# A graph network's first layer: 384 table rows for 250 edges, bond parts on GpSimd, node features by partition

**Profiler page.** How to read it: one execution, slowest core, us unless ns; L and a number is a source line. 1 busy time by engine, 2 the same in 40 slices (tenths; PEclk the granted TensorE clock), 3 DMA queues, 4 the chain that set the end, 5 groups by cost and what they waited for, 6 DMA issues and landing times. The chain is left out here.

```text
span 1903.0 us, 39792 instructions
## 1 busy us (share of the span) xinstructions
PE 1637.4 (86%) x11550; PEld 1315.3 (69%) x11551; DVE 1412.5 (74%) x1644; ACT 1099.2 (58%) x1632; POOL 610.6 (32%) x507
## 2 busy tenths in 40 slices
PE   4377877778799999999999869999999999999774
PEld 3144544445799999999999846666666666666574
DVE  4256565656899999999999647777777776767784
ACT  4011111112699999999999536666666665656551
POOL 0211111111000000000000068888888888887000
PEclk9988787888899999999999879999999999999655
DMA  8588788877000000000000044444444444433000
GB/s 243 131 177 173 170 173 171 173 170 175 7 1 0 0 0 0 0 0 0 0 0 0 1 93 102 92 91 101 92 95 97 99 92 93 95 89 77 1 0 9
DMA packets 194475, 146.73 MB, mean 77 GB/s; under 512 B 154303, under 2 KB 177135, under 8 KB 194440
## 3 DMA queue, kind: packets, MB, share of 16 engines
q1 hardware_dynamic: 106208, 97.20, 21.3%
q0 software_dynamic: 26928, 27.77, 7.7%
q10 hardware_dynamic: 61304, 21.35, 5.1%
HBM read 123.63 MB, written 22.09 MB: 77 GB/s over the span
## 5 line engine op out<-in xcount | busy, mean ns | idle before, releaser
L1122 PE MATMUL src_sums_ps<-src_place,src_masked 125*128 125x400 f32 x3200 | 582.1, 344 | 5.7 <-DVE src_place L1083 5.7
L1122 PEld LDWEIGHTS src_sums_ps<-src_place,src_masked 125*128 125x128 f32 x3200 | 581.7, 188 | 6.5 <-DVE src_masked L1076 6.4
L1366 POOL DMA_INDIRECT node_rows_m<-hidden_table,src_id_m x400 | 524.5, 1311 | 122.1 <-issue 114.8
L1387 DVE TENSOR_SCALAR pick_m<-index_m,consts_sb 128x1000 fp32r<-128x1000 int16 x550 | 431.7, 836 | 177.4 <-PE gather_ps_m L1518 165.0
L1518 PE MATMUL gather_ps_m<-pick_m,pair_parts 128*128 128x500 f32 x1300 | 390.9, 416 | 9.0 <-DVE pick_m L1387 9.0
L812 DVE SCALAR_TENSOR_TENSOR product_m<-near_m,consts_sb,spread_ps_m 128x1000 f32<-128x1000 uint8 x200 | 247.5, 1255 | 190.6 <-PE spread_ps_m L866 153.0
L1044 ACT ACTIVATE src_place<-node_iota,src_quarter_col 125x800 fp32r<-125x800 int16 x300 | 287.9, 960 | 53.7 <-PE src_sums_ps L1122 53.6
L1083 DVE TENSOR_SCALAR src_place<-node_iota,src_quarter_col 125x800 fp32r<-125x800 int16 x500 | 298.8, 631 | 10.1 <-PE src_sums_ps L1122 2.7
L1518 PEld LDWEIGHTS gather_ps_m<-pick_m,pair_parts 128*128 128x128 f32 x1300 | 224.6, 191 | 96.6 <-issue 46.6
L1050 ACT ACTIVATE src_place<-src_place 125x800 fp32r<-125x800 f32 x300 | 247.5, 857 | 0.0
L1076 DVE TENSOR_TENSOR src_masked<-src_parts,src_quarter_mask 125x2048 fp32r<-125x2048 f32 x100 | 228.5, 2285 | 0.1
(11 more groups left out here) (140 smaller groups left out, 1486.1 us busy)
## 6 DMA issues: line engine op xcount, KB each, us to landing
table_rows_m<-edge_table ACTq DMA_DIRECT2D x400, 32.0 KB, 3.5
table_rows_m<-edge_table SPq DMA_DIRECT2D x400, 32.0 KB, 3.3
bonds_m<-bond_parts_dram SPq DMA_DIRECT2D x50, 250.0 KB, 3.5
near_m<-near_table SPq DMA_DIRECT2D x50, 250.0 KB, 4.2
index_m<-row_table SPq DMA_DIRECT2D x50, 250.0 KB
bond_m<-bond_parts_dram SPq DMA_DIRECT2D x100, 125.0 KB
bond_m<-bond_parts_dram SPq DMA_DIRECT2D x200, 62.5 KB
mask_m<-half_table SPq DMA_DIRECT2D x100, 125.0 KB, 3.0
```

The source lines that it names most:

```text
L1122: last = nc.tensor.matmul(sums_ps[:, a, b, 0:HALF_QUARTER], masked[:, slot, t, 2 * a:2 * a + 2, :].rearrange("p q c -> p (q c)"), place[:, ...
L1366: pool.indirect_dma_start(node_rows[:, slot, t, :], None, hidden_table, bass.IndirectOffsetOnAxis(src_id[:, at:at + 1], 0)).then_inc(rows_ ...
L1387: nc.vector.tensor_scalar(pick[:, pick_slot(h), :], index[:, slot, :], node_id[:, h:h + 1], None, ALU.is_equal).then_inc(pick_ready, 1)
```

**Starting point.**

| what | before |
|---|---|
| median of three executions | 1904.16 us (1901.69 to 1905.3) |
| the profiled execution, time / span | 1904.56 us / 1903.0 us |
| TensorE, VectorE, ScalarE, GpSimd busy over the span | 86%, 74%, 58%, 32% |
| span 150 to 300 us (messages): VectorE / TensorE busy | 89.02 / 116.60 us of 150 |
| same stretch: granted TensorE clock, DMA share, GB/s | 0.83, 0.80, 171 |
| one product (VectorE, 128x1000), mean | 1255 ns, 200 of them |
| all DMA packets; of them under 512 bytes | 194475; 154303 |

**Computes.**

```python
# layer 0
edge_mats = (edge_attr_16 @ kernel + bias).reshape(e, 32, 32)     # one 32x32 matrix per edge
neighbors = x[dst]                                                # column 1 of the pair index is dst
transformed = einsum('eij,ej->ei', edge_mats, neighbors)
x = layernorm(x + segment_sum(transformed, src))
# layer 1
m = relu(concat(x[src], edge_attr_16) @ W1.T + b1)
z = segment_sum(m, dst) / max(count, 1)
x = layernorm(x + relu(z @ W2.T + b2))
```

**Modification.** A piece is now 250 edges (four per turn, it was eight of 125) with 384 table rows in three chunks (it was 256 in two), so that there are three spreads, products and turns per 1000 edges. All row loads are issued by SyncE. The transposed result goes into the bank of the turn, and TensorE waits for its copy before that bank is written again. GpSimd makes the high part too, and issues the next chunk's load before it stores the parts. The node features come from an array laid out by partition and padded on the host, in one load, and their padding is no longer cleared on the chip. In the diff two small parts are left out: the renamed argument in the signature, and the same in the host's dictionary, where `x_nodes` is reshaped to tiles and transposed to partition, tile, feature.

```diff
--- before.py
+++ after.py
@@ -43,9 +43,9 @@
 QUARTERS = 4
 WINDOW_NODES = NODE_TILE // SPLIT
 SPAN = BANK - WINDOW_NODES
-PIECE = EDGE_TILE
+PIECE = 2 * EDGE_TILE
 PIECES = SUPER // PIECE
-CLOSE_CHUNKS = 2
+CLOSE_CHUNKS = 3
 CLOSE_ROWS = CLOSE_CHUNKS * 128
 BONDS_AT = (48, 64, 0, 96)
 EARLY_SUPERS = 8
@@ -265,21 +265,19 @@
                 sp.dma_start(by_segment(bond_parts_dram[0:BOND, 0:EARLY]), early_high[:, :].bitcast(F32)).then_inc(early_stored, 16)
                 sp.dma_start(by_segment(bond_parts_dram[BOND:, 0:EARLY]), early_low[:, :].bitcast(F32)).then_inc(early_stored, 16)
                 sp.dma_start(node_iota[:, :], node_row.partition_broadcast(EDGE_TILE)).then_inc(nodes_loaded, 16)
-                sp.wait_ge(cleared, 1)
-                sp.dma_start(node_feats[:, 0:FULL, :], x[0:FULL * NODE_TILE, :].rearrange("(h p) d -> p h d", p=NODE_TILE)).then_inc(nodes_loaded, 16)
-                sp.dma_start(node_feats[0:TAIL, FULL, :], x[FULL * NODE_TILE:N, :]).then_inc(nodes_loaded, 16)
+                sp.dma_start(node_feats[:, :, :], x_nodes).then_inc(nodes_loaded, 16)
                 sp.wait_ge(halves_ready, 2)
                 for side in range(2):
                     for half in range(HALVES):
                         sp.dma_start(by_prep(half_table[side, half, :]), halves[:, side, half, :]).then_inc(rows_stored, 16)
                 sp.wait_ge(early_stored, 32)
                 sp.wait_ge(rows_stored, 16 * (3 + 2 * HALVES))
-                sp.wait_ge(nodes_loaded, 48)
+                sp.wait_ge(nodes_loaded, 32)
 
             @block.gpsimd
             def _(pool):
 
-                for t in (node_feats[:, FULL:TABLE_TILES, :], w1_node_parts[:, :, :].bitcast(F32), w1_edge_parts[:, :].bitcast(F32), zeros[:, :]):
+                for t in (w1_node_parts[:, :, :].bitcast(F32), w1_edge_parts[:, :].bitcast(F32), zeros[:, :]):
                     last = nc.gpsimd.memset(t, 0.0)
                 last.then_inc(cleared, 1)
                 pool.wait_ge(early_split, 1)
@@ -766,8 +764,6 @@
 
             return isinstance(s, int) and s < n
 
-        SYNC_PIECES, SCALAR_PIECES = range(PIECES // 2), range(PIECES // 2, PIECES)
-
         def load_rows(engine, queue, s, slot, pieces):
 
             _, first_rows = nc.values_load_multi_w_load_instructions(
@@ -799,7 +795,7 @@
                 if not early(s, TABLE_SLOTS):
                     sp.wait_ge(turned_done, s * CLOSE_CHUNKS - (TABLE_SLOTS - 1) * CLOSE_CHUNKS)
                     sp.sem_inc(slot_free, 1)
-                load_rows(sp, mybir.EngineType.SP, s, slot, SYNC_PIECES)
+                load_rows(sp, mybir.EngineType.SP, s, slot, range(PIECES))
 
             fourfold_loop(sp, body, first=EARLY_SUPERS // TABLE_SLOTS)
 
@@ -819,9 +815,7 @@
 
             return (turned_ps, send_ps)[slot % 2]
 
-        def send_bank(slot):
-
-            return spread_ps[:, SUPER_GROUPS * CLOSE_CHUNKS + slot % 2, :]
+        send_bank = turn_bank
 
         def scalar_close(act):
             def copy_turned(s, slot):
@@ -834,26 +828,12 @@
                 nc.scalar.activation(messages[:, bass.ds(s * SUPER_TILES, SUPER_TILES), :].rearrange("p (w j) d -> p j w d", j=2),
                                      send_bank(slot)[0:EDGE_TILE, 0:SUPER_TILES * D].rearrange("p (j w d) -> p j w d", j=2, d=D), ACT.Copy).then_inc(send_copied, 1)
 
-            def split_bonds(s, slot):
-
-                count = s // CHUNK_SUPERS if isinstance(s, int) else (s - slot) // CHUNK_SUPERS
-                if slot == 1:
-                    act.wait_ge(chunk_loaded, count * 16 + 16)
-                    wait(act, chunk_stored, count * 32)
-                    nc.scalar.activation(chunk_high[:, :], chunk_whole[:, :], ACT.Copy).then_inc(high_done, 1)
-
             def body(s, slot):
                 if not early(s, 2):
                     copy_sent(s - 2, slot)
                 if not early(s, 1):
                     copy_turned(s - 1, slot - 1)
-                if not (isinstance(s, int) and (s < 1 or s - 1 + TABLE_SLOTS >= SUPERS)):
-                    load_rows(act, mybir.EngineType.Activation, s - 1 + TABLE_SLOTS, (slot - 1) % TABLE_SLOTS, SCALAR_PIECES)
-                if not (isinstance(s, int) and s >= BOND_CHUNKS * CHUNK_SUPERS):
-                    split_bonds(s, slot)
-
-            for s in range(TABLE_SLOTS):
-                load_rows(act, mybir.EngineType.Activation, s, s, SCALAR_PIECES)
+
             fourfold_loop(act, body, last=EARLY_SUPERS // TABLE_SLOTS)
             copy_sent(SUPERS - 2, 0)
             copy_turned(SUPERS - 1, 1)
@@ -869,12 +849,9 @@
 
             def turn(s, slot, c):
                 to = turn_bank(slot)[:, 0:SUPER_GROUPS * EDGE_TILE]
-                for j in range(2):
-                    for w in range(GROUP_TILES):
-                        q = w * 2 + j
-                        last = nc.tensor.matmul(to[w * D:(w + 1) * D, j * PIECE:(j + 1) * PIECE], table_rows[:, slot, q, c, :],
-                                                product[:, slot % 2, c, q * PIECE:(q + 1) * PIECE],
-                                                start=c == 0 and j == 0, stop=c == CLOSE_CHUNKS - 1, skip_group_check=True)
+                for w in range(PIECES):
+                    last = nc.tensor.matmul(to[w * D:(w + 1) * D, :], table_rows[:, slot, w, c, :], product[:, slot % 2, c, w * PIECE:(w + 1) * PIECE],
+                                            start=c == 0, stop=c == CLOSE_CHUNKS - 1, skip_group_check=True)
                 last.then_inc(turned_done, 1)
 
             def send(s, slot):
@@ -896,6 +873,8 @@
                         before = (slot - 1) % TABLE_SLOTS
                         if c == 0:
                             pe.wait_ge(table_loaded[before], rounds(s - 1, before) * 16 * PIECES)
+                            if not early(s, 3):
+                                pe.wait_ge(send_copied, s - 2)
                         turn(s - 1, before, c)
 
             pe.wait_ge(ones_set, 2)
@@ -903,6 +882,7 @@
             send(SUPERS - 2, 0)
             last_slot = (SUPERS - 1) % TABLE_SLOTS
             pe.wait_ge(table_loaded[last_slot], rounds(SUPERS - 1, last_slot) * 16 * PIECES)
+            pe.wait_ge(send_copied, SUPERS - 2)
             for c in range(CLOSE_CHUNKS):
                 pe.wait_ge(product_done, (SUPERS - 1) * CLOSE_CHUNKS + c + 1)
                 turn(SUPERS - 1, last_slot, c)
@@ -919,22 +899,28 @@
                 start = EARLY_SUPERS * SUPER + i * CHUNK
                 pool.dma_start(chunk_whole[:, :], by_segment(bond_rows[:, bass.ds(start, CHUNK)])).then_inc(chunk_loaded, 16)
 
-            def split(i):
+            def split(i, more):
                 start = EARLY_SUPERS * SUPER + i * CHUNK
+                pool.wait_ge(chunk_loaded, i * 16 + 16)
+                wait(pool, chunk_stored, i * 32)
+                pool.sem_inc(chunk_free, 1)
+                nc.gpsimd.tensor_copy(chunk_high[:, :], chunk_whole[:, :]).then_inc(high_done, 1)
                 pool.wait_ge(high_done, i + 1)
                 nc.gpsimd.tensor_tensor(chunk_low[:, :], chunk_whole[:, :], chunk_high[:, :], ALU.subtract).then_inc(low_done, 1)
                 pool.wait_ge(low_done, i + 1)
                 pool.sem_inc(chunk_ready, 1)
+                if more:
+                    load(i + 1)
                 for part, of in ((bond_parts_dram[0:BOND, :], chunk_high), (bond_parts_dram[BOND:, :], chunk_low)):
                     pool.dma_start(by_segment(part[:, bass.ds(start, CHUNK)]), of[:, :].bitcast(F32)).then_inc(chunk_stored, 16)
-                pool.wait_ge(chunk_stored, i * 32 + 32)
-                pool.sem_inc(chunk_free, 1)
 
             load(0)
-            split(0)
-            with pool.Fori(1, BOND_CHUNKS) as i:
-                load(i)
-                split(i)
+            pool.wait_ge(ones_set, 2)
+            split(0, True)
+            with pool.Fori(1, BOND_CHUNKS - 1) as i:
+                split(i, True)
+            split(BOND_CHUNKS - 1, False)
+            pool.wait_ge(chunk_stored, 32 * BOND_CHUNKS)
 
         far_sync, far_vector, far_scalar, far_tensor, far_pool = far
 
@@ -1766,6 +1752,9 @@
     x_tiles[:x.shape[0]] = x
     x_tiles = x_tiles.reshape(-1, groups, NODE_TILE, D).transpose(1, 3, 0, 2).reshape(groups * D, -1, NODE_TILE)
 
+    x_nodes = np.zeros((-(-nodes // (HALVES * NODE_TILE)) * HALVES * NODE_TILE, D), np.float32)
+    x_nodes[:x.shape[0]] = x
+
     def full(block, at=0):
 
         rows = np.zeros((128, block.reshape(block.shape[0], -1).shape[1]), np.float32)
@@ -1799,7 +1788,7 @@
     arrays = laid_out(**inputs)
     nc = bacc.Bacc("TRN2", target_bir_lowering=False, num_devices=1)
     args = {n: nc.dram_tensor(n, v.shape, mybir.dt.from_np(v.dtype), kind="ExternalInput").ap() for n, v in arrays.items()}
-    out = nc.dram_tensor("out", arrays["x"].shape, F32, kind="ExternalOutput").ap()
+    out = nc.dram_tensor("out", inputs["x"].shape, F32, kind="ExternalOutput").ap()
```

(6 more changed lines are left out.)

**Effect.** The kernel needs nearly the same time, 0.4% less.

| what | before | after |
|---|---|---|
| median of eight executions each | 1905.06 us | 1897.62 us (1895.41 to 1899.11) |
| ratio, 95% interval | | 0.996 (0.9949 to 0.9971) |
| the profiled execution, time / span | 1904.56 / 1903.0 us | 1895.41 / 1893.8 us |
| message stage opens (GpSimd clears the bonds) | 67.87 us | 70.12 us |
| first product | 81.06 us | 82.96 us |

The account below looks back on a forecast made before the run. The prediction took a serial chain of bond chunks over DMA latencies as the old bound and the third product as the new one. 1904 us, minus 20 in the message stage and 15 in the opening, made about 1870, eight in ten between 1854 and 1888.

Parts of the forecast that it names:

- What bounded the old message stage: Message stage: one serial chain over DMA latencies (bond load, rounding, subtraction, stores), not VectorE or TensorE, sets 4.01 us a turn.
- estimate of 12 us for a round of the reworked chain: GpSimd's bond chunks: about 7 us of store latency plus some 5 of copy, subtraction and issue, for four turns.
- SyncE's single queue and DMA would suffice: Row loads: 192 instead of 256 KB a turn give DMA room; four SyncE issues of about 0.5 us fit into 3.8.
- the rework as the cure: Message stage: rounding on GpSimd and loading before the stores takes the chain off the path; ScalarE never waits for bonds again.
- The turn of 3.8 us: Message stage: with a third product as the new bound, 380 us for 100 turns instead of 400.6, minus 20 us.
- the discount of 0.1 us for each wider turn: TensorE in the message stage: the wider turn products save perhaps 0.1 us each.
- The 3.86 us that the prediction got before the discount: TensorE's turn: the free-running 2.64 us plus 1.22 us for a third spread and turn.
- The opening, minus 15 us: Before the message stage: one contiguous node feature load ends SyncE's 19.93 us hang; the stage opens near 52 instead of 67.9.
- The rest of the kernel, taken as unchanged: Behind the last product: the forecast's sum has no term for this stretch.

**Why the prediction was wrong.**

**The main cause.** The kernel won 7.4 us because its message stage, freed of the bound that held it, runs straight into the third chunk that the same change gave it, and because the opening gained nothing. The old loop of 4.01 us a turn waited for a serial chain of bond chunks (load, round on ScalarE, subtract, store, next load). Reworking that chain alone in the old kernel, with two chunks per 1000 edges, gave 3.60 us a turn and 1867.76 us. With 384 rows for 250 edges, hence three spreads, products and turns, the loop runs at 3.86 us, and the whole is 1897.62 us. With the third chunk left uncomputed, the changed kernel took 1862.55 us.

The forecast had the third chunk in it, so that isn't why it was too high. It promised 35 us, and the two profiled executions are 9.2 us apart. Of the 25.8 us between, 16.9 lie in the opening (1.9 us later instead of 15 earlier), 5.2 in the message stage (14.8 us won instead of 20) and 3.7 behind it (where nothing was forecast).

**What bounded the old message stage: right.** The prediction named the serial chain, not an engine, and the new chain alone confirmed it with 35 us. Its estimate of 12 us for a round of the reworked chain was high: in the changed kernel one round took 10.2 us, from one load's issue at 199.45 us to the next at 209.66. That SyncE's single queue and DMA would suffice held too: row loads land in 2.2 us (median) where they took 3.3 to 3.5.

**What the rework is worth inside the change: not seen.** The prediction told the rework as the cure. In the changed kernel the old chain does as well: put back there, it left the turn at 3.86 us and the kernel at 1895.22 us. One round of it fits into the 15.44 us of four longer turns, its load and store landing in 5.0 and 5.4 us instead of 5.8 and 6.2. So the step from 4.01 to 3.86 us came without the rework; whether lighter DMA traffic, the longer turn or row loads taken off ScalarE made room for the old chain wasn't separated.

**The turn of 3.8 us: right mechanism, small miss.** It was 3.86 us: 385.7 us over 100 turns where 380 had been forecast, so the message stage gave 14.8 us instead of 20. The term that was mis-sized is the discount of 0.1 us for each wider turn: four products of 250 columns took 0.63 us, eight of 125 had taken 0.64, and the spread-to-spread step stayed 1.21 us. Nor did the sum follow from its terms, as three discounts make 3.56 us and 3.8 was taken. The 3.86 us that the prediction got before the discount was the measured value.

**The opening, minus 15 us: the step that failed.** The prediction read SyncE's 19.93 us of issue for the node features as time on the path, and took 15 us off for it. The hang came from the small pieces, but it wasn't on the path: what was issued earlier without it landed no earlier. With the node features' load alone changed in the old kernel, the half tables left 18.6 us earlier and were waited for 18.3 us, the first product came at 82.04 us where it had been 81.06, and the kernel took 1901.79 us against 1902.68. What ends the opening is transfers that only some of the DMA engines carry: the DMA share falls from 1.01 to 0.31 and 0.23 before it ends, and between 60 and 64 us exactly five packets are under way for 3.5 of the 4 us. Loading the node numbers into 128 partitions instead of 125 moved 19 KB more and brought the first product 5.6 us forward, to 77.40 us (3.0 to 5.7 us against three executions with the same opening otherwise), and the kernel to 1889.69 us; the load then had six or more of its packets under way for 2.5 us, where it had them for 0.05 to 0.42 us with 125 partitions. Moved into the message stage, its 125 packets of 0.27 us each took 6.7 us in all, five at a time, where the author's estimate had 6.3 us. The 2.0 us of the same estimate, for all 16 engines, no run shows: with 128 partitions the packets of the load, mixed with others, ran from 43.5 to 58.2 us. What decides how many engines a load gets, and which they are, no trace here tells.

**The rest of the kernel, taken as unchanged: within its spread.** Behind the last product the profiled execution took 3.7 us longer than before, 3.0 of them between the source stage and the sums over dst. Eight kernels with that code unchanged in substance lay between 1282.2 and 1288.3 us in that stretch, and nothing here tells what moves it.

**What stays open.** The loop without a third chunk stops at 3.57 to 3.60 us, with TensorE waiting for bond loads that land 3.6 us after issue. That mean hides two paces: 3.67 to 3.81 us a turn while GpSimd's chain runs beside it, at a DMA share of 0.78 to 0.90, and 3.27 to 3.40 us once the chain has finished. How much of the rest is latency, how much DMA traffic, and how much the lower granted clock (0.90 to 0.93 in the first of the two) wasn't separated. That two slots are too few for that latency is argued from the timeline; a third slot wasn't tried. Whether TensorE or VectorE alone would set 3.86 us wasn't separated: both are within 5% of it, TensorE nearer (busy for 250.00 of 250 us, VectorE for 238.65). And in the five kernels with the changed preparation SyncE gets past the landing of its first small stores at 34.2 to 38.6 us, in the three others at 31.7 to 32.9; what delays it, and whether it costs the opening anything, wasn't looked into.

**What to carry to other kernels.**

When a loop is bound by a chain of latencies, price the engines' free-running pace with the change's own extra work in it before counting the freed time: here 4.01 us could only fall to 3.86, because the third chunk came along, and the forecast, which did this, missed the turn by only 0.06 us. A long DMA issue is on the path only if what is issued behind it would also land earlier: here the half tables left 18.6 us earlier and were waited for 18.3 us. Where the DMA share is near 1 at that time and falls before the stage ends (here from 1.01 to 0.31), ask how many engines carry the last bytes, and try other partition counts: 128 rather than 125 brought the first product 5.6 us forward here. Take a change apart: one of its parts alone was worth 35 us, and the whole 7.

**What the runs showed of the hardware.**

Adding three partitions to a broadcast load of 781 KB, and so 19 KB, let six or more of its packets be under way at once for 2.5 us, where it had been 0.42 us at most, and brought the first product from 82.96 to 77.40 us and the ratio to the kernel before from 0.996 to 0.992. With the node features in one contiguous load, 3000 packets fewer, SyncE's longest issue for them took 3.23 us instead of 19.93, and the time stayed the same (ratio 0.9996). A load and a store of 250 KB each on GpSimd's queue landed in 5.0 and 5.4 us at a DMA share of 0.69 and in 5.8 and 6.2 us at 0.81. TensorE's granted clock was 0.83 in a message stage with stalls (the kernel before, 150 to 300 us), 0.50 in some stretches and 1.00 in others: a pair of spreads took 1.20 us at 258.73 us, where the granted clock was 0.50, and 0.73 us at 260.79, where it was 1.00. It was 1.00 in the loop of 3.86 us a turn, where TensorE is never idle in the trace.
